# Routed experts in 24 groups of 128 rows, gate and up products transposed, weights stationary

## The diff under test

An expert gets 48 slots in place of 64, and the 3072 rows are cut into 24 groups of 128 rows without regard to where an expert begins; eight experts (three groups) are a block. The gate and up products have the weights of one expert stationary (96 columns) and its 48 transposed rows moving, and give the hidden values transposed, for a block in one bank each. SiLU is done once for a block, and its result goes as the stationary operand into the down products, cut into pieces of up to 32 rows, since the engine's output rows begin at multiples of 32; where a piece spans two experts, the later expert is computed for the whole piece, and the earlier one then written over its first rows. The routing weight of a row is found by a mask over the block's eight experts and a sum. Positions are shifted by a half in the slot tables. The rest of the tables is renamed from pairs to groups. The core of the diff:

```diff
-SLOTS = 64
-SHIFT = 56
+SLOTS = 48
+SHIFT = 64
 ROWS = E * SLOTS
 KEYS = C + E
 HROWS = B * N + 1
 YROWS = B * N * TOPK
-PAIRS = E // 2
-RING = 18
+GROUPS = ROWS // P
+BLOCKS = E // 8
+PER = GROUPS // BLOCKS
+WIDE = PER * P
 YBUF = 4
-WBUF = 16
+WBUF = 12
 OBUF = 14
 XBUF = 18
-AHEAD = 14
-QUADS = RING // 2
+AHEAD = 12
+QUADS = 9
 NBUF = 2
...
+        own = sb("own", [P, PER, 8])
+        w_one = sb("w_one", [P, 2, 8])
+        xt = [mod_b[i][:].rearrange("p a c -> p (a c)").rearrange("p (k r) -> p k r", k=KC) for i in range(NBUF)]
+        gate_buf = w_qkv[:].rearrange("p k c -> p (k c)")
+        e_exp = [gate_buf[0:F, WIDE * i:WIDE * i + WIDE] for i in range(NBUF)]
+        e_h = [gate_buf[0:F, WIDE * (NBUF + i):WIDE * (NBUF + i) + WIDE] for i in range(NBUF)]
...
-        e_gups = [ps_s[:, i, 0:2 * F] for i in range(NBUF)]
-        e_hts = [ps_s[0:F, NBUF + i, 0:P] for i in range(NBUF)]
+        e_gate = [ps_s[0:F, 2 * i, 0:WIDE] for i in range(NBUF)]
+        e_up = [ps_s[0:F, 2 * i + 1, 0:WIDE] for i in range(NBUF)]
...
-            for k in range(PAIRS // 2 - QUADS):
-                sp.wait_ge(S["dnp"], 2 * k + 2)
+            for k in range(E // 4 - QUADS):
+                sp.wait_ge(S["dnp"], PER * (k // 2) + 2 + k % 2)
                 load_quad(QUADS + k, k)
...
             for q in range(AHEAD):
                 get(q)
             pool.wait_ge(S["st_fill"], 16 * B)
-            for q in range(PAIRS):
+            for q in range(GROUPS):
                 put(q)
-                if AHEAD + q < PAIRS:
+                if AHEAD + q < GROUPS:
...
-            def pair_step(q):
-                if not before(q, 0) and not at_end(q, PAIRS):
-
-                    act.wait_ge(S["gup"], q + 1)
-                    a.activation(e_exp[q % NBUF], e_gups[q % NBUF][:, 0:F], ACT.Tanh,
-                                 scale=0.5).then_inc(S["ge_exp"], 1)
-                if not before(q, 1) and not at_end(q, PAIRS + 1):
-
-                    act.wait_ge(S["htp"], q)
-                    copy(e_ht[(q - 1) % NBUF], e_hts[(q - 1) % NBUF]).then_inc(S["ht_taken"], 1)
-                if not before(q, 2):
-
-                    n = q % NBUF
-                    act.wait_ge(S["dnp"], q - 1)
-                    act.wait_ge(S["wcol_ready"], q - 1)
-                    seen(act, S[f"st_put{(q - 2) % OBUF // 2}"], 32 * ((q - 2) // OBUF))
-                    copy(e_out[(q - 2) % OBUF], e_dn[n], wcol[(q - 2) % WBUF][:, 0:1]).then_inc(S["e_evac"], 1)
-
-            pair_steps(pair_step)
+            def weigh(q):
+                act.wait_ge(S["dnp"], q + 1)
+                act.wait_ge(S["wcol_ready"], q + 1)
+                seen(act, S[f"st_put{q % OBUF // 2}"], 32 * (q // OBUF))
+                copy(e_out[q % OBUF], e_dn[q % NBUF], wcol[q % WBUF][:, 0:1]).then_inc(S["e_evac"], 1)
+
+            def block_step(k):
+                if k >= 1:
+                    for q in range(PER * (k - 1), PER * k - 1):
+                        weigh(q)
+                if k < BLOCKS:
+                    act.wait_ge(S["gup"], k + 1)
+                    seen(act, S["gh_ready"], k - 1)
+                    a.activation(e_exp[k % NBUF], e_gate[k % NBUF], ACT.Tanh, scale=0.5).then_inc(S["ge_exp"], 1)
+                if k >= 1:
+                    weigh(PER * k - 1)
+
+            block_steps(block_step)
...
+            dve.wait_ge(S["c_const"], 10)
+            v.tensor_scalar(row_base[:], row_base[:], 0.5, None, ALU.subtract).then_inc(S["c_half"], 1)
+            v.tensor_scalar(rise[:], rise[:], 0.5, None, ALU.subtract).then_inc(S["c_half"], 1)
...
-            def pair_step(q):
-                if not at_end(q, PAIRS - 1):
-
-                    n = (q + 1) % NBUF
-                    dve.wait_ge(S["xtp"], q + 2)
-                    seen(dve, S["gup"], q)
-                    v.tensor_copy(xt[n].rearrange("p k r -> p (k r)"), e_xt[n]).then_inc(S["xt_taken"], 1)
-                if not before(q, 0) and not at_end(q, PAIRS):
-
-                    n = q % NBUF
-                    dve.wait_ge(S["ge_exp"], q + 1)
-                    v.scalar_tensor_tensor(out=e_gu[n], in0=e_exp[n], scalar=1.0, in1=e_gups[n][:, 0:F],
+            def take_rows(q):
+                m, x, w = q % PER, q % XBUF, q % WBUF
+                dve.wait_ge(S["xtp"], q + 1)
+                seen(dve, S["gup"], q // PER - 1)
+                v.tensor_copy(xt[q // PER % NBUF][:, :, P * m:P * m + P], e_xt[q % NBUF].rearrange("p (k r) -> p k r", k=KC)
+                              ).then_inc(S["xt_taken"], 1)
+                v.tensor_tensor(w_one[:, q % 2], xr[x][:, C + 8 * (q // PER):C + 8 * (q // PER) + 8], own[:, m],
+                                ALU.mult).then_inc(S["w_part"], 1)
+
+            def take_weights(q):
+                dve.wait_ge(S["w_part"], q + 1)
+                seen(dve, S["e_evac"], q + 1 - WBUF)
+                v.tensor_reduce(wcol[q % WBUF], w_one[:, q % 2], AX_X, ALU.add).then_inc(S["wcol_ready"], 1)
+
+            def block_step(k):
+                if k == 0:
+                    for q in range(PER):
+                        take_rows(q)
+                        take_weights(q)
+                else:
+                    n = (k - 1) % NBUF
+                    dve.wait_ge(S["ge_exp"], k)
+                    v.scalar_tensor_tensor(out=e_exp[n], in0=e_exp[n], scalar=1.0, in1=e_gate[n],
                                            op0=ALU.add, op1=ALU.mult).then_inc(S["silu_step"], 1)
-                    dve.wait_ge(S["silu_step"], q + 1)
-                    v.scalar_tensor_tensor(out=e_h[n], in0=e_gu[n], scalar=0.5, in1=e_gups[n][:, F:2 * F],
+                    dve.wait_ge(S["silu_step"], k)
+                    seen(dve, S["dnp"], PER * (k - 2))
+                    v.scalar_tensor_tensor(out=e_h[n], in0=e_exp[n], scalar=0.5, in1=e_up[n],
                                            op0=ALU.mult, op1=ALU.mult).then_inc(S["gh_ready"], 1)
-                if not at_end(q, PAIRS - 1):
-
-                    x, w = (q + 1) % XBUF, (q + 1) % WBUF
-                    seen(dve, S["e_evac"], q + 2 - WBUF)
-                    for half in range(2):
-                        rows = slice(SLOTS * half, SLOTS * half + SLOTS)
-                        e = 2 * q + (2 + half)
-                        last = v.tensor_scalar(wcol[w][rows], xr[x][rows, C + e:C + e + 1], ROUTE_SCALE, None, ALU.mult)
-                    last.then_inc(S["wcol_ready"], 1)
-
-            pair_steps(pair_step)
+                if k + 1 < BLOCKS:
+                    for q in range(PER * (k + 1), PER * (k + 2)):
+                        take_rows(q)
+                        take_weights(q)
+
+            dve.wait_ge(S["c_const"], 15)
+            block_steps(block_step)
...
-            def pair_step(q):
-                if not at_end(q, PAIRS - 1):
-                    n = (q + 1) % NBUF
-                    n, x = (q + 1) % NBUF, (q + 1) % XBUF
-                    pe.wait_ge(S[f"ld_xr{x}"], 16 * ((q + 1) // XBUF + 1))
-                    seen(pe, S["xt_taken"], q)
+            def rows_in(q):
+                pe.wait_ge(S[f"ld_xr{q % XBUF}"], 16 * (q // XBUF + 1))
+                seen(pe, S["xt_taken"], q + 1 - NBUF)
+                for k in range(KC):
+                    last = mm.transpose(e_xt[q % NBUF][:, P * k:P * k + P], xr[q % XBUF][:, k:C:KC], ident[:])
+                last.then_inc(S["xtp"], 1)
+
+            def gate_up_of(e):
+                n, col, slot = e // 8 % NBUF, SLOTS * (e % 8), e // 4 % QUADS
+                if e % 8 == 0:
+                    pe.wait_ge(S["xt_taken"], PER * (e // 8 + 1))
+                    seen(pe, S["gh_ready"], e // 8 + 1 - NBUF)
+                if e % 4 == 0:
+                    pe.wait_ge(S[f"ld_quad{slot}"], 48 * (e // 4 // QUADS + 1))
+                for half, ps in enumerate((e_gate[n], e_up[n])):
                     for k in range(KC):
-                        last = mm.transpose(e_xt[n][:, P * k:P * k + P], xr[x][:, k:C:KC], ident[:])
-                    last.then_inc(S["xtp"], 1)
-                if not before(q, 0) and not at_end(q, PAIRS):
-                    n, slot = q % NBUF, q % RING
-                    pe.wait_ge(S["xt_taken"], q + 1)
-
-                    if slot % 2 == 0:
-                        pe.wait_ge(S[f"ld_quad{slot // 2}"], 48 * (q // RING + 1))
-                    for half in range(2):
-                        rows = slice(SLOTS * half, SLOTS * half + SLOTS)
-                        for k in range(KC):
-                            last = mm.matmul(e_gups[n][rows].rearrange("p (g f) -> p g f", f=F), xt[n][:, k, rows],
-                                             egu[:, slot // 2, :, 2 * (slot % 2) + half, k],
-                                             start=(k == 0), stop=(k == KC - 1))
+                        last = mm.matmul(ps[:, col:col + SLOTS], egu[:, slot, half, e % 4, k], xt[n][:, k, col:col + SLOTS],
+                                        start=(k == 0), stop=(k == KC - 1))
```

(149 more changed lines are left out.)

## The computation

```python
E, K, H, F = (64, 6, 256, 96)
CAP = 2 * (256 * K // E)                      # 48
buf = zeros((E, CAP + 1, H)).at[se, slot].set(x[tok])[:, :CAP]
h = silu(einsum('ech,ehf->ecf', buf, w_gate)) * einsum('ech,ehf->ecf', buf, w_up)
out = einsum('ecf,efh->ech', h, w_down)
gathered = out[se, minimum(pos, CAP - 1)] * valid[:, None]
y = segment_sum(gathered * w, tok, num_segments=T)
# x = x + gb * (y + shared expert)
```

## The kernel as it stood

| | before |
|---|---|
| median time | 410.32 us |
| profiled execution: time | 408.51 us |
| profiled execution: span | 406.8 us |
| mean granted TensorE clock | 0.87 |
| PE busy | 298.9 us (73%) |
| PE weight load busy | 223.6 us (55%) |
| VectorE busy | 247.4 us (61%) |
| ScalarE busy | 132.6 us (33%) |
| GpSimd busy | 116.8 us (29%) |
| PE busy from 300 to 320 us | 20.00 us |
| PE busy from 366 to 407 us | 24.53 us |
| chain of waits: PE, issue, DVE, DMA, POOL | 33%, 25%, 13%, 11%, 11% |

### One profiled run, no edit

The page is one execution under the profiler, slowest core; times in us unless marked ns, Lnnn a source line. Parts: engine busy times, 40 slices in busy tenths (PEclk is TensorE's granted clock), DMA queues, the critical chain, the costliest instruction groups (busy, mean ns, idle before and its releaser), DMA issues.

```text
span 406.8 us, 7031 instructions
## 1 busy us (share of the span) xinstructions
PE 298.9 (73%) x2480; PEld 223.6 (55%) x2480; DVE 247.4 (61%) x933; ACT 132.6 (33%) x365; POOL 116.8 (29%) x146
## 2 busy tenths in 40 slices
PE   3695994995968959959779584623999979506754
PEld 3572783873856858848668563422555535205543
DVE  3757126677877687788775878652555545205854
ACT  5330230421453434704533451450444434300000
POOL 5210103203211231032111303007777777730000
PEclk9999597896996998989969986655999999856999
DMA  5940699999801403124014001003699994149992
GB/s 173 328 161 5 210 337 219 210 343 218 270 32 41 156 32 131 67 73 155 35 40 155 34 1 34 1 33 87 159 264 281 267 270 128 53 146 422 418 402 83
DMA packets 52707, 65.82 MB, mean 162 GB/s; under 512 B 4446, under 2 KB 47568, under 8 KB 52672
## 3 DMA queue, kind: packets, MB, share of 16 engines
q1 hardware_dynamic: 34224, 42.66, 36.1%
q10 hardware_dynamic: 15376, 15.47, 10.9%
q0 software_dynamic: 3072, 7.25, 6.9%
HBM read 46.03 MB, written 21.53 MB: 166 GB/s over the span
## 4 chain that ended last, share of the span: by engine, by line
PE 33%; issue 25%; DVE 13%; DMA 11%; POOL 11%; ACT 4%; SPq 1%; POOLq 0%; DVEq 0%
DMA egu<-y_dram 7%; PE ps_s L1335 6%; PE ps_o L1211 4%; PE ps_a L1115 3%; PE ps_o L1207 2%; POOL rstd L413 2%; POOL h2row L427 2%; POOL z L423 2%; PE ps_c L1239 2%; DMA decay<-h_dram,tok_ix 2%; PE ps_c L1348 2%; PE ps_o L1348 2%; PE ps_a L1219 2%; PE ps_s L1342 2%; PE ps_b L1324 2%
## 5 line engine op out<-in xcount | busy, mean ns | idle before, releaser
L413 POOL TENSOR_TENSOR rstd<-ve,half_exp 128x2 f32<-128x2 f32 x15 | 11.1, 737 | 151.5 <-DVE ve L646 151.5
L806 DVE TENSOR_TENSOR scm<-ps_s,decay 128x2048 f32<-128x2048 f32 x16 | 36.6, 2288 | 15.5 <-PE ps_s L1190 15.5
L1219 PE MATMUL ps_a<-ident,h2row 128*128 128x128 f32 x32 | 7.7, 386 | 36.1 <-POOL h2row L427 36.1
L1361 PE MATMUL ps_a<-egu,ident 128*128 128x256 f32 x48 | 13.4, 436 | 23.4 <-DVE egu L1028 23.4
L1028 DVE TENSOR_TENSOR egu<-egu 128x1536 f32<-128x1536 f32 x8 | 14.1, 1758 | 26.7 <-DMA egu<-y_dram 26.7
L542 ACT ACTIVATE h_both<-rise,place 128x128 bf16<-128x128 f32 x96 | 28.9, 402 | 2.0 <-DVE place L911 2.0
L1335 PE MATMUL ps_s<-egu,x 128*64 128x192 f32 x256 | 29.1, 348 | 0.0
L498 ACT ACTIVATE h2T<-ps_a 128x512 f32<-128x512 f32 x8 | 4.8, 598 | 63.8 <-PE ps_a L1219 63.8
L1219 PEld LDWEIGHTS ps_a<-ident,h2row 128*128 128x128 f32 x32 | 4.9, 189 | 37.1 <-POOL h2row L427 37.1
L1211 PE MATMUL ps_o<-scm,v_eo 128*32 128x128 f32 x512 | 25.0, 339 | 0.0
L1361 PEld LDWEIGHTS ps_a<-egu,ident 128*128 128x128 f32 x48 | 10.2, 220 | 26.7 <-issue 18.8
(11 more groups left out here) (241 smaller groups left out, 731.4 us busy)
## 6 DMA issues: line engine op xcount, KB each, us to landing
y_dram<-y_zeros ACTq DMA_DIRECT2D x8, 1536.0 KB, 6.1
egu<-y_dram SPq DMA_DIRECT2D x16, 768.0 KB, 9.5
egu<-in_L_ffn_w_gate SPq DMA_DIRECT2D x16, 384.0 KB, 10.9
egu<-in_L_ffn_w_up SPq DMA_DIRECT2D x16, 384.0 KB, 11.6
ed<-in_L_ffn_w_down SPq DMA_DIRECT2D x16, 384.0 KB, 12.5
mod_b<-mod_dram SPq DMA_DIRECT2D x8, 384.0 KB, 4.0
h_dram<-h2row SPq DMA_DIRECT2D x8, 320.0 KB, 2.3
pre<-in_L_attn_x SPq DMA_DIRECT2D x8, 256.0 KB, 6.6
```

Source lines behind the costliest of these rows:

```text
L413: g.tensor_tensor(out_, in_, half_exp[:, which], ALU.pow).then_inc(S[done], 1)
L806: v.tensor_tensor(scm[:].rearrange("p r j q t -> p (r j q t)"), ps_s[:].rearrange("p r n -> p (r n)"), decay[:].rearrange("p r j q t -> p ...
L1219: last = mm.transpose(ps_a[:, N * j + T * i:N * j + T * i + T], h2row[b % HBUF][:, i, P * j:P * j + P], ident[:])
L1361: last = mm.matmul(ysum[b % 2][:, C * i:C * i + C], ident[:], y[:, i, j], start=(j == 0), stop=(j == 2))
```

## Forecast, written ahead of the run

PE was taken to set the pace of the expert stage: 93 us from 281.4, ending near 375, last scatter near 377 in place of 359. That +18 us was lowered to +13, giving 423 us, range 405 to 441.

## Timing with the edit

The kernel now needs 14.6% more time.

The changed kernel takes 468.58 us (median of 10 runs, 466.98 to 470.44), the kernel before 409.62 us in the same comparison: a ratio of 1.146, with a 95% interval of 1.143 to 1.149. Ratios with an interval leave out executions in a second, slower state of the core (one of the ten of the kernel before), so they need not be the quotient of the medians. It is 59 us slower. The forecast was slower, 423 us, at most 441.

What follows compares the result with a forecast made beforehand.

Steps and rivals of the forecast that it cites:

- 93 us of PE work in the stage: Expert stage on PE: 54 us gate and up, 10 input transposes, 24 down products, about 5 filling and draining.
- The direction: Whole kernel: slower by over 1%, chance 0.70; within 1% had 0.12, faster by over 1% 0.18.
- The loads set the pace of gate and up: Gate and up products: 512 instructions, streams too short to hide weight loads, 105 ns each, 54 us against 26 before.
- The input transposes: Expert stage on PE: 24 groups at 0.43 us each, 10 us.
- The down products: Expert stage on PE: 5.3 matmuls a group in place of 2, 1.0 us a group, 24 us against 19.
- Less work for GpSimd, and no longer the end: Gathers and scatters: 16 of 64 go, GpSimd needs some 62 us in place of 83, no longer sets the end.
- The case for a faster kernel, 402 us: Gate and up: loads hide behind other matmuls at 50 ns each, 26 us; scatters end near 350; faster by over 1%: 0.18.

## Afterwards

### Why the prediction was right in direction and far off in size

**Main cause.** The expert stage ran at half the TensorE clock. In the changed kernel the granted clock was 0.50 (the 1.2 GHz level) over the whole stage, 281 to 415 us, with PE busy in all 134 of them; in the kernel before it rose to 1.00 (2.4 GHz) about 4 us into the stage. With nothing but seven matmuls of 512 columns added ahead of the stage, in PE's wait for the first rows, the clock was 1.00 throughout the stage and the changed kernel took 410.6 us in place of 468.6. That is 58 of the 59 us. The low level came with the operand order: with the transposed gate and up products alone, in the old 64-slot layout, the kernel took 465.9 us at 0.50, and 408.9 us with the added matmuls.

**The step that failed: the sum was made of durations at the full clock.** The prediction forecast 423 us, slower, from 93 us of PE work in the stage. It took the down products (0.58 us a pair), the transposes (0.43) and the weight loads from rows of the kernel before, nearly all of them at a clock of 1.00, and never asked whether the new stream would be granted that clock. At 0.50 a block of eight experts took 10.5 us of gate and up products, 5.6 of down products and 1.35 of input transposes (17.44 in all); over eight blocks that is some 84, 45 and 11 us where the forecast had 54, 24 and 10, and PE's work in the stage lasted 135 us (279.7 to 415.2) in place of 93. Both kernels enter the stage at 0.50, after PE had done little in the five microseconds from 275 to 280 (0.67 us of work before, 1.65 in the changed kernel). In the kernel before, some 4 us of products with 192 moving columns raised it. Products that move 48 columns behind each load of 96 did not, in 134 us; moving 96 columns behind the same loads raised it near 285 us and gave 410.9 us. The Trainium skill, "TensorE: Matmul & The Clock Gate", section "What's actually happening", says that the low level is the default and that activity of the engine releases it. The added matmuls and the stream of 96 moving columns agree with that (the clock went from 0.50 to 1.00 within each). If one takes the busy row of PE in the profile for that activity, this case contradicts it, with 134 us without a gap at 0.50.

**The direction came true by luck.** At the clock of the rows that the sum was made of, the changed kernel takes 1.004 times the time before (1.000 to 1.008), the same within 1%, to which the forecast gave a chance of 0.12. "Slower by over 1%", given 0.70, came true through a cost that the sum does not hold.

**The loads set the pace of gate and up: right, the size too high for the full clock.** I estimated 105 ns for each of 512 instructions, 66 at the least. The two rows it stood on measure different things: the busy time per load for 64 columns (66 ns) and the duration of one load for 128 (192 ns; by that measure a load of 64 lasts 140). At 1.00 the instructions take 83 ns (sixteen in 1.32 us), and the eight that follow down products 101; at 0.50 they take 157 and 181. A block of 9.54 us at the full clock leaves 5.7 for gate and up, so that term is 46 us and not 54. The input transposes took 0.29 us a group there and not 0.43, 7 us and not 10. The same page of the Trainium skill, section "LDWEIGHTS (loading the stationary operand)", gives a load's time by its columns alone, which makes 80 ns for 96 columns, an estimate: the measured pace of 83 agrees, the 157 at the low level does not, and the rule has no term for the clock.

**The down products: right.** The estimate was 1.0 us a group; at 1.00 it is 0.99 to 1.00, at 0.50 it is 1.87. At the full clock the packing in pieces of up to 32 rows costs what it was reckoned to cost.

**Less work for GpSimd, and no longer the end: right.** Its busy time fell from 116.8 to 100.7 us, and it waits for ScalarE's results between scatters. In the kernel before its queue of scatters ended the stage, 8.0 us after PE (358.8 against 350.8). With eight matmuls of 512 columns ahead of the stage, and so at the full clock, the changed kernel's PE ends at 360.5 us (the forecast said 375) and the last scatter 1.9 us later, at 362.4. So the 6 us gained behind PE are used up by PE's own end, 9.6 us later, and the whole is worth nothing: 1.004 times the time before.

**The case for a faster kernel, 402 us, had the pace of the loads too low.** It needed 50 ns an instruction in gate and up, where 83 were measured at the full clock. The stated range of 405 to 441 holds the time at the high level of the clock (410.6) and not the one at the low level (468.6); no term and no rival of the forecast spoke of the clock.

### What to carry to other kernels

Before adding up durations of a stage, read the granted clock in the rows they come from, and ask whether the changed stream will be granted the same, above all where moving columns become few and loads many. A PE row without a gap is no sign of the full clock. Where a stage begins after a wait of PE, a few wide matmuls in that wait can raise the clock: here seven of them lasted 8.6 us, the wait 8.2, and they were worth 58 us. A short moving operand can also be widened: at the full clock, behind a load of 96 columns, the second 48 columns cost 2.5 ns an instruction.

### What the runs showed of the hardware

- A stream can keep either level of the clock. In one execution of the changed kernel, with five matmuls of 512 columns (6.2 us) put into the middle of the stage, the same instructions ran 65 us at 0.50 before them and 41 us at 1.00 behind them, to the end of the stage. Which feature of the stream keeps it from rising was not isolated: 48 and 64 moving columns behind a load of 96 stayed low, 96 rose.
- At 0.50, 48 and 64 moving columns behind a load of 96 take the same 157 ns; at 1.00, 48 and 96 columns take 83 and 85 ns. An instruction that moves 256 columns takes 239 ns (12 in 2.87 us, where the results are read back at the end of the kernel before), so 96 columns alone would take some 90 ns by proportion, an estimate. That leaves no time for a load of its own: the load of the next weights, over all 128 rows of the array, must run beside them. The Trainium skill, "TensorE: Matmul & The Clock Gate", section "The mechanism", says first that a load can be pulled ahead of running matmuls when it goes to another row group or to a background weight buffer, and then that it overlaps them only when the row group differs; the measurement contradicts the second and fits the first.
- Both kinds of work in this stage follow the clock: the down products, which move 256 columns behind loads of up to 32, went from 1.87 to 1.00 us a group, the gate and up instructions, 48 columns behind loads of 96, from 157 to 83 ns.
